# Tiles only for experts that have tokens, the places of experts without tokens free at once, and the loads of experts 6 and 7 swapped

## What was changed

An expert without tokens gets no tile any more, save experts 0, 2 and 4, which keep at least one. The number of routed tiles stays 70, so the tiles that fall away go to the end and are counted to expert 7. The count at which a place is free is now the number of tiles up to the expert's end if it has tiles, and 1 (reached from the start of the stage) if it has none. Expert 7 is loaded ahead of expert 6, so what a tile waits for is the turn of its expert's load (tile_load) and no longer its expert's number; three small VectorE operations work that turn out, and one more works out the counts. SyncE's queue waits at its end until all loads have landed.

```diff
@@ -32,6 +32,8 @@
 
 SLOT_TILES = (BATCH * SEQ * TOPK + TOPK * (P - 1) + (EXPERTS - TOPK) * P) // P
 assert SLOT_TILES % 2 == 0
+LOAD_ORDER = (0, 1, 2, 3, 4, 5, 7, 6)
+NONE_EMPTY = range(0, 5, 2)
 EPS = 1e-5
 A1 = PATCH + 1
 BLK = 2 * HID + DIM
@@ -157,6 +159,7 @@
 
         words = words_of(ge_words)
         totals, ntiles, ends, starts, below, spare = (words(EXPERTS) for _ in range(6))
+        never_none = ntiles.rearrange("p (a b) -> p a b", b=NONE_EMPTY.step)[:, 0:len(NONE_EMPTY), 0]
         int_e = words(EXPERTS).bitcast(u32)
         row_f = words(1)
         te_sum, te_place = (words(SLOT_TILES, parts=1) for _ in range(2))
@@ -234,9 +237,9 @@
         listed_by = listed[:].rearrange("p (n w) -> p n w", w=2)
         slot_idx = sb("slot_idx", [P, SLOT_TILES], u32)
         slot_score = sb("slot_score", [P, SLOT_TILES])
-        tile_expert = sb("tile_expert", [1, SLOT_TILES], u32)
+        tile_load = sb("tile_load", [1, SLOT_TILES], u32)
         tile_place = sb("tile_place", [1, SLOT_TILES], u32)
-        first_tile = sb("first_tile", [1, EXPERTS], u32)
+        place_free = sb("place_free", [1, EXPERTS], u32)
 
 
         g_idx = [sb(f"g_idx{c}", [P, 1], u32) for c in range(2)]
@@ -361,7 +364,7 @@
             def load_matrix(e, m):
 
                 if e > 0:
-                    sp.wait_ge(s_expert[m], 16 * MATRIX_DMAS[m] * e)
+                    sp.wait_ge(s_expert[m], 16 * MATRIX_DMAS[m] * LOAD_ORDER.index(e))
                 for k in range(KT):
                     o = (e % RING_PLACES) * PLACE + k * 2 * BLK
                     src = parts_dram[e * KT + k]
@@ -420,11 +423,14 @@
                 sp.wait_ge(s_gather[c], 16)
             load_expert(2)
             load_expert(3)
-            for e in range(RING_PLACES, EXPERTS):
-
-                sp.wait_ge(R["e_yps"], sp.value_load(first_tile[0:1, e - 3:e - 2], min_val=1,
+            for e in LOAD_ORDER[RING_PLACES:]:
+
+                gone = e - RING_PLACES
+                sp.wait_ge(R["e_yps"], sp.value_load(place_free[0:1, gone:gone + 1], min_val=1,
                                                      max_val=SLOT_TILES + 1))
                 load_expert(e)
+            for m in range(3):
+                sp.wait_ge(s_expert[m], 16 * MATRIX_DMAS[m] * EXPERTS)
 
 
         @block.gpsimd
@@ -1138,7 +1144,7 @@
             link(V.tensor_scalar(int_e[:], int_e[:], LOG_P, None, ALU.logical_shift_right))
             link(V.tensor_copy(ntiles[:], int_e[:]))
 
-            link(V.tensor_scalar(ntiles[:], ntiles[:], 1.0, None, ALU.max))
+            link(V.tensor_scalar(never_none, never_none, 1.0, None, ALU.max))
             link(V.tensor_tensor_scan(ends[:], one8[:], ntiles[:], 0.0, ALU.mult, ALU.add))
             V.tensor_tensor(starts[:], ends[:], ntiles[:], ALU.subtract)
             V.tensor_scalar(spare[:], ntiles[:], -1.0, float(REGION), ALU.mult, ALU.add)
@@ -1162,13 +1168,18 @@
                 link(V.scalar_tensor_tensor(out=te_sum[:], in0=iota_s[:], scalar=ends[0:1, e:e + 1], in1=te_sum[:],
                                             op0=ALU.is_ge, op1=ALU.add))
             link(V.tensor_scalar(te_sum[:], te_sum[:], float(EXPERTS - 1), None, ALU.min))
-            V.tensor_copy(tile_expert[:], te_sum[:])
+            link(V.tensor_scalar(te_place[:], te_sum[:], float(EXPERTS - 1), -2.0, ALU.is_ge, ALU.mult))
+            link(V.scalar_tensor_tensor(out=te_turn[:], in0=te_sum[:], scalar=float(EXPERTS - 2), in1=te_place[:],
+                                        op0=ALU.is_ge, op1=ALU.add))
+            link(V.tensor_tensor(tile_load[:], te_sum[:], te_turn[:], ALU.add))
             link(V.tensor_copy(te_place[:], te_sum[:]))
             for m in range(RING_PLACES, EXPERTS, RING_PLACES):
                 link(V.tensor_scalar(te_turn[:], te_sum[:], float(m), float(RING_PLACES), ALU.is_ge, ALU.mult))
                 link(V.tensor_tensor(te_place[:], te_place[:], te_turn[:], ALU.subtract))
             V.tensor_copy(tile_place[:], te_place[:])
-            V.tensor_scalar(first_tile[:], starts[0:1, :], 1.0, None, ALU.add)
+            link(V.scalar_tensor_tensor(out=starts[0:1, :], in0=ntiles[0:1, :], scalar=0.0, in1=ends[0:1, :],
+                                        op0=ALU.is_gt, op1=ALU.mult))
+            V.tensor_scalar(place_free[:], starts[0:1, :], 1.0, None, ALU.add)
 
             dve.wait_ge(s_listed, 16 * TOPK)
             V.tensor_tensor(listed[0:SLOT_TILES, :], listed[0:SLOT_TILES, :], listed_too[0:SLOT_TILES, :],
@@ -1502,33 +1513,33 @@
                 transpose_channels(bank[3], ract).then_inc(R["e_htps"], 1)
 
             def down(j, place):
-                weights_in(2, expert_of(j))
+                weights_in(2, load_of(j))
                 pe.wait_ge(R["e_htsb"], j + 1)
                 pe.wait_ge(R["e_ysb"], j)
                 down_products(bank[4], rhT_hl, lambda k, m: weights(place, k, 2 * HID, DIM)[m],
                               lambda: pe.wait_ge(R["e_hlo"], j + 1)).then_inc(R["e_yps"], 1)
 
-            def expert_of(j):
-                return pe.value_load(tile_expert[0:1, bass.ds(j, 1)], min_val=0, max_val=EXPERTS - 1)
-
-            def weights_in(m, e):
-                pe.wait_ge(s_expert[m], 16 * MATRIX_DMAS[m] * (e + 1))
+            def load_of(j):
+                return pe.value_load(tile_load[0:1, bass.ds(j, 1)], min_val=0, max_val=EXPERTS - 1)
+
+            def weights_in(m, load):
+                pe.wait_ge(s_expert[m], 16 * MATRIX_DMAS[m] * (load + 1))
 
             def place_of(j):
                 return pe.value_load(tile_place[0:1, bass.ds(j, 1)], min_val=0, max_val=RING_PLACES - 1)
 
             def slot_tile(t, c, before=True, after=True):
                 j = 2 * t + c
-                e = expert_of(j)
+                load = load_of(j)
                 place = place_of(j)
-                weights_in(0, e)
+                weights_in(0, load)
                 pe.wait_ge(R["e_xsb"], j + 1)
                 if before:
                     pe.wait_ge(R["e_act"], j)
                 up(j, place, 0, bank[1], R["e_h1ps"])
                 if before:
                     transpose_hidden(j - 1)
-                weights_in(1, e)
+                weights_in(1, load)
                 up(j, place, HID, bank[2], R["e_h3ps"])
                 if after:
                     transpose_rows(t + c, 1 - c)
```

## The program it belongs to

```python
scores = softmax(xf @ gate_w)                          # xf: 4032 x 512
_, sel = top_k(scores + expert_bias[None, :], 2)
counts = bincount(sel.reshape(-1), length=8)           # tokens of each expert
order = argsort(sel.reshape(-1), stable=True)          # slots, sorted by expert
routed_in = xf[order // 2] * top_scores_sorted[:, None]
h = silu(ragged_dot(routed_in, w1, counts)) * ragged_dot(routed_in, w3, counts)
out = shared_expert(xf).at[order // 2].add(ragged_dot(h, w2, counts))
```

## The kernel as it stood

| what | value |
|---|---|
| time, median of 3 runs | 1174.38 us (1172.85 to 1178.71) |
| profiled execution: its time | 1172.31 us |
| profiled execution: span, first to last instruction | 1170.6 us |
| TensorE (PE) busy | 1135.9 us, 97% of the span |
| VectorE (DVE) busy | 596.6 us, 51% |
| ScalarE (ACT) busy | 357.2 us, 31% |
| GpSimd (POOL) busy | 444.7 us, 38% |
| mean granted TensorE clock | 0.986 of full speed |

### Profiler output for the unedited kernel

One profiled execution on the slowest core, in us unless ns is written; L12 is line 12 of the kernel. 1 busy time (PEld: TensorE's weight loads), 2 busy tenths in 40 slices (PEclk: granted clock), 3 DMA queues, 4 the chain that ended last, 5 costly groups with the idle time before them and its releaser, 6 DMA issues.

```text
span 1170.6 us, 22292 instructions
## 1 busy us (share of the span) xinstructions
PE 1135.9 (97%) x6563; PEld 980.5 (84%) x6564; DVE 596.6 (51%) x1649; ACT 357.2 (31%) x886; POOL 444.7 (38%) x604
## 2 busy tenths in 40 slices
PE   8999999999999999998899999999999999999985
PEld 8868888888888878887888888888888888888874
DVE  0446777777777777777333333333333333333322
ACT  2334444444444444442112222121212121221210
POOL 3133334444444344454233333333333334333321
PEclk9999999999999999997999999999999999999998
DMA  9415555555588955553693333333883333333493
GB/s 336 191 38 189 189 190 189 188 188 188 188 314 302 317 198 190 189 178 102 232 307 63 63 63 65 63 65 67 250 252 63 63 63 63 63 63 62 93 348 80
DMA packets 73914, 184.77 MB, mean 158 GB/s; under 512 B 10140, under 2 KB 31160, under 8 KB 69654
## 3 DMA queue, kind: packets, MB, share of 16 engines
q1 hardware_dynamic: 55574, 146.08, 35.8%
q0 software_dynamic: 18304, 38.24, 17.6%
HBM read 101.62 MB, written 82.64 MB: 157 GB/s over the span
## 4 chain that ended last, share of the span: by engine, by line
PE 87%; DMA 4%; DVE 4%; SPq 2%; issue 1%; ACT 0%; POOL 0%; DVEq 0%; POOLq 0%; ACTq 0%
PE bank L1301 16%; PE bank L1302 15%; PE bank L1305 15%; PE bank L1319 12%; PE bank L1323 6%; PE bank L1311 3%; PE bank L1486 2%; PE bank L1275 2%; PE bank L1324 2%; PE bank L1320 2%; PE bank L1362 2%; SPq L370 2%; DMA ring<-expert_parts 1%; PE bank L1356 1%; DMA fold<-in_WqT 1%; PE bank L1412 1%
## 5 line engine op out<-in xcount | busy, mean ns | idle before, releaser
L1301 PE MATMUL bank<-ring,xnT_hl 128*128 x560 | 211.0, 377 | 6.1 <-DMA ring<-expert_parts 4.9
L1302 PE MATMUL bank<-ring,xnT_hl 128*128 x560 | 204.0, 364 | 0.0
L1209 DVE TENSOR_TENSOR hT_hl<-bank,hT_hl 128x512 fp32r<-128x512 f32 x70 | 48.4, 691 | 195.7 <-ACT hT_hl L785 195.7
L785 ACT ACTIVATE hT_hl<-bank 128x512 fp32r<-128x512 f32 x70 | 41.9, 599 | 343.5 <-PE bank L1312 343.5
L536 POOL TENSOR_TENSOR blk_hl<-cutting,blk_hl 128x1408 fp32r<-128x1408 f32 x31 | 99.6, 3214 | 107.1 <-ACT blk_hl L735 99.8
L1305 PE MATMUL bank<-ring,xnT_hl 128*128 x560 | 136.5, 366 | 0.0
L1301 PEld LDWEIGHTS bank<-ring,xnT_hl 128*128 128x128 f32 x560 | 105.7, 189 | 16.4 <-issue 7.4
L1319 PE MATMUL bank<-ring,hT_hl 128*128 x420 | 115.0, 409 | 0.9 <-ACT hT_hl L785 0.9
L1302 PEld LDWEIGHTS bank<-ring,xnT_hl 128*128 128x128 f32 x560 | 105.8, 189 | 8.7
L1305 PEld LDWEIGHTS bank<-ring,xnT_hl 128*128 128x128 f32 x560 | 106.3, 190 | 7.2
L1301 PE MATMUL bank<-shared,xnT_hl 128*128 128x456 f32 (+1 forms) x256 | 102.4, 400 | 0.5 <-ACT xnT_hl L699 0.5
(11 more groups left out here) (256 smaller groups left out, 2285.3 us busy)
## 6 DMA issues: line engine op xcount, KB each, us to landing
expert_parts<-blk_hl SPq DMA_DIRECT2D x32, 1408.0 KB, 5.8
ring<-expert_parts SPq DMA_DIRECT2D x64, 448.0 KB, 8.3
cutting<-in_wpack SPq DMA_DIRECT2D x32, 704.0 KB, 7.5
ring<-expert_parts SPq DMA_DIRECT2D x24, 512.0 KB, 11.6
xn_rows<-xn SPq DMA_DIRECT2D x32, 256.0 KB, 5.2
rows_out<-acc SPq DMA_DIRECT2D x32, 256.0 KB
fold<-in_WqT SPq DMA_DIRECT2D x3, 1024.0 KB, 10.0
fold<-in_WkT SPq DMA_DIRECT2D x3, 1024.0 KB, 19.2
```

The costliest lines, as they stand in the source:

```text
L785: A(rhT_hl[:, 0], bank[3][:].rearrange("p (k t) -> p k t", k=KT), ACT.Copy).then_inc(R["e_htsb"], 1)
L1209: V.tensor_tensor(rhT_hl[:, 1], bank[3][:].rearrange("p (k t) -> p k t", k=KT), part(rhT_hl, 0), ALU.subtract).then_inc(R["e_hlo"], 1)
L1301: MM(dst, x[0], w[0], start=start and n == 0, stop=False)
L1302: MM(dst, x[0], w[1], start=False, stop=False)
```

## Measured

Change in run time: -0.49%.

The changed kernel took 1167.55 us, median of 6 runs (1166.29 to 1172.38), against 1173.89 us of the kernel before, median of 6 (1172.85 to 1178.71). The ratio is 0.9951 with a 95% interval of 0.9936 to 0.9967: faster by 0.49% (0.33 to 0.64%), which is 5.8 us (3.9 to 7.5); the plain medians differ by 6.3 us.

The account below looks back on a forecast made before the run. The prediction took TensorE to bound the routed stage, with its products unchanged. Removing the load wait (-6.0 us) and adding VectorE operations (+0.8 us) gave -5.2 us, or 0.44%: 1169.2 us expected, from 1166.0 to 1175.5.

Parts of the forecast that it names:

- a late load of weights that TensorE stood for: Near the routed stage's end, tile 68 waits for expert 7's late load; removing this saves 6.0 us, slower products included.
- The condition that the rows did not show: Experts 3 to 6, one tile each, have no tokens: place 3 is free from the start, expert 6's load delays no tile.
- The strongest counter-case: Expert 3 or 6 has tokens: tile 66 or 65 waits about twice today's wait, near 1182 us; chance of slower 0.15.
- The cost, 0.8 us of VectorE: Between the stages, four more linked VectorE operations less one copy delay the first routed tile by about 0.8 us.

## Review

### Why the prediction was right

The prediction was 1169.2 us, 5.2 us (0.44%) less than before: a late load's wait falls away, some VectorE work is added. The changed kernel took 1167.55 us, 6.3 us less by the medians and 5.8 us by the ratio, 0.9951 [0.9936, 0.9967]. Forecast and result both lie just under half a per cent; that they do is luck, since the interval, 0.33 to 0.64%, lies on both sides of it.

**The main cause, a late load of weights that TensorE stood for, was right.** In the kernel before, expert 7's weights were loaded behind expert 6's, which had to wait until a long-used place came free 5 tiles before the end; TensorE stood 3.75 us for their w1 part in one profile and 5.00 in another. With the change the load leaves at 864 us, 249 us ahead of its use, and the last tiles pass at the steady 16.53 us a pair. With the changed kernel's load of expert 7 sent only at the start of that expert's first tile TensorE stood 10.53 us and the kernel took 1181.62 us, ratio 1.0058 to the kernel before; with it sent three tiles ahead, so that two loads still ran near the end of the stage, the kernel took 1166.73 us, ratio 0.9935. So the wait that is gone is the cause of the gain, and not the traffic.

**The condition that the rows did not show held.** The prediction rested on the experts with one tile each, 3 and 6 above all, having no tokens; it said that the rows do not show this, so here it had guessed well. After the change expert 7's load followed expert 5's without a pause, so expert 3's place in the ring was free from the start; and no tile waited for expert 6. The strongest counter-case, tokens for expert 3 or 6 and a tile that waits for its load, some 1182 us, did not come. What such a wait does two versions show, run once each: with every expert given a tile the kernel took 1191.29 us (the kernel before took 1179.36 and 1176.28 us in the same session), with a wait of 19.88 us in one tile, and with the load order left as it was 1198.35 us, with a wait of 26.39 us. All three parts of the change are needed together: tiles given up, the place free at once, and the loads swapped; without any one the kernel was slower than before.

**The size of that wait is known only roughly.** The prediction took it from one profile as 6.0 us, clock included; a second profile of the same kernel, from a session in which it ran a little longer (1176.28 and 1179.36 us), showed 7.34 us (two pairs of tiles that differ by the wait took 16.53 and 23.87 us). Beside the first profile the changed kernel's path, from VectorE's first operation on the list to the end, is 4.2 us shorter, beside the second 6.2 us, and 3.9 to 7.5 us were measured. So the forecast of 5.2 us can't be told from the outcome, and which of the two sizes is the usual one stays open. The first profiled run, at 1172.31 us, was below all 21 timed runs of its kernel, but of the 3.9 us between the spans of the two profiles only 1.3 are the wait; 1.8 are when the list landed.

**The cost, 0.8 us of VectorE, was right.** The chain of operations that works out the lists between the stages grew by 0.80 us beside one profile and 0.87 beside the other, and it is on the path: with 40 more linked operations in it the stretch grew by 8.84 us and the time rose by some 8 us. In single runs the cost can be smaller: with expert 7's load held back VectorE stood 0.28 us behind the new operations for the DMA of the second list, so there they did not end last.

**A small term was not foreseen.** TensorE fills the time until the lists are there with 88 transposes. In the profile of the changed kernel these ended 5.0 us before the lists came, at most 0.9 us of it through the longer chain and the rest because the list landed late, and the first routed tile then ran at a lower clock. TensorE, in stretches of 6 us in the changed kernel (length, busy time and instructions, granted clock as a share of full speed, DMA share, GB/s):

```profile
566.00:572.00 6.00, 1.00 (x8) 0.92 0.69 269
572.00:578.00 6.00, 4.20 (x13) 0.50 0.21 53
578.00:584.00 6.00, 5.57 (x22) 0.72 0.93 314
584.00:590.00 6.00, 5.59 (x31) 1.00 1.05 389
```

From 566 to 572 it worked 1.00 us; then it was granted 0.50, the lower of its levels, 1.2 GHz, until some way into the first tile. From the end of the lists to tile 65 it took 540.63 us, 1.36 more than in the first profile of the kernel before, where the transposes had lasted until the lists came, but only 0.47 more than in the second, where TensorE had waited 4.3 us too. In the five edited versions, all with the longer chain, the same stretch up to tile 64 took 531.4 to 532.4 us, on both sides of the 531.9 of that second profile. So no part of the 0.47 is shown to be the change's. The Trainium skill, page "TensorE: Matmul & The Clock Gate", part 1, names two states of the array's clock, 1.2 GHz when it has been idle and 2.4 GHz when it is busy; the trace agrees, with 0.50 behind the wait and 1.00 later.

### What to carry to other kernels

With loads issued in a fixed order on one queue, look at which load waits for a place and who stands behind it: a load nobody needs soon can hold up one that is needed next, and moving it behind took the whole wait away here. Such a move pays only if the place it goes to is really free by then; here the change with any one of its three parts left out was a loss, so such parts must be priced together. And read a wait that is to be removed from two profiles: two samples of the same race between a load and a tile, 6.0 and 7.3 us, differed by a fifth.

TensorE busy was 97% of the span before and after, so that share showed neither the wait nor its end. The Trainium skill, page "Trainium Kernel Development and Optimization", section "Performance Expectations", says that matmul busy time is a bad measure of how close a kernel is to roofline, because matmuls are pipelined. No run here tests that reason; what the rows show is 97% with and without a wait of 3.75 us, 0.3% of the span.

### What the runs showed of the hardware

A wait of TensorE costs more than its length. A wait of 3.75 us and a second of 0.30 ahead of w3 cost 6.0 us in one profile, and a wait of 5.00 us cost 7.34 in the other: 2.0 to 2.3 us on top, by products that came every 0.37 us and not every 0.20 for a while behind the wait. The granted clock was 0.66 there (1138 to 1142 us) in the first profile and 0.53 (1140 to 1144 us) in the second, and 1.00 in the 4 us behind. The second, short wait of the first profile:

```profile
1140.64 0.50 PE L1301 MATMUL bank<-ring,xnT_hl 128*128 x1 [0.30 <-DMA ring<-expert_parts]
```

The surcharge hardly grows with the wait. In the versions whose tiles waited 10.53, 19.88 and 26.39 us, the time from tile 64 to the last product was 13.2, 22.2 and 28.9 us longer than the changed kernel's 53.44 us: 2.7, 2.3 and 2.5 us on top.

A whole load of one expert's weights, 13 DMAs, took 12.4 and 12.9 us from its first issue to the first issue of the next load behind it, and the w1 part of that next one was in 16.2 and 16.8 us after its first issue. With no other load ahead of it on the queue, in the version that sent expert 7's load at the start of its first tile, the w1 part was in 10.5 us after the first issue.
